# Fourteen more weight blocks as high and low halves, and a new order of L0's blocks, L3's exponentials and the lows, in a four-layer attention and feed-forward kernel on eight cores

## Chip, cores and metric

The kernel runs on all 8 cores of one Trainium2 chip, two batches of 64 rows (128 rows) on each; the cores don't talk to each other. The metric is the device time in microseconds of the slowest core for one execution. An engine's name in the profile: PE is TensorE, DVE VectorE, ACT ScalarE, POOL GpSimd, SP the engine that issues the DMAs.

## The reference, cut to what matters

```python
x = x + L0_xattn(layernorm(x), ctx)      # 1 head of 512: q = n@Wq+b, k = rms(ctx)@Wk+b, both RMS-normed; attends rms(ctx)
x = x + L0_ffn(layernorm(x))             # base + 28 experts of rank 8, top 2
x = x + L1_xattn(layernorm(x), ctx, mask)  # 32 query heads, 8 key/value heads of 128, rotary, @wo
x = x + L1_ffn(layernorm(x))             # one 512x512 weight from 4-bit values, plus bias
x = x + L2_xattn(layernorm(x), ctx, mask)  # 32 / 8 heads, q and k RMS-normed per head, @Wo
x = x + L2_ffn(layernorm(x))             # 4 experts of rank 16, top 2
x = x + L3_xattn(layernorm(x), ctx)      # 32 / 4 heads; keys and values from ctx and from x, @Wo
x = x + L3_ffn(layernorm(x))             # base + bias + 8 mixed experts of rank 16
# x, ctx: 16 x 64 x 512 float32; an attention: softmax(q k' * 128**-0.5 + mask) v @ wo
```

## The kernel before

Everything is float32 and stays in SBUF; the weights pass through once. They are cut into blocks of 512x512 (1 MB), in the order of the list STREAM (line 81), and loaded by SP into a ring of 10 slots (lines 326 to 356): a block's load is issued when the block ten places earlier has been used. PE multiplies each block with 128 rows, with the rows (or the context, or an attention output) as the stationary operand, four chunks of 128 rows of the weight.

A block is used in one of two ways. A plain ("native") block is read as float32 from the ring by `stream_raw` (line 1035, matmuls at line 1042): four matmuls, which the profile shows as eight records. A block in halves is first split: ACT copies it to a fp32r tile (`high_half`, line 381, two activations of 128x1024, line 390), DVE subtracts that from the block and writes the rest as fp32r in the place of the block (`low_w`, line 685, line 689), and `stream` (line 999) makes twelve fp32r matmuls: high by high (line 1024), low weights by high rows (line 1011), high weights by low rows (line 1017). There are 4 high areas (HIGH), so a block waits for the use of the one four splits back. The split of a block is asked for at a fixed step of a layer (SPLIT_AT, lines 110 to 114). Before, 23 blocks are in halves: queries 4 to 7 of L1, L2 and L3, keys of L2, keys and values of L3 from the context, outputs 4 to 6 of L2 and 4 to 7 of L3. An output block in halves also needs its rows split: ACT writes the high part, DVE the low one (`low_o`, line 894, line 899).

An attention layer (`attend`, one on each engine: ACT line 568, DVE line 877, PE line 1219) goes in 12 steps over 8 groups of 4 heads, each step holding work of five groups. At step i PE does the output of group i-4 (`output`, line 1250, matmuls at line 1261), query block i, with the scores of group i-2 inside it (`scores`, line 1221, lines 1236 and 1246), the turning of query i-1 (line 1110), the turning of the probabilities of group i-3 (line 1271) and output block i-4. From step 7 on the output and scores of the next group go inside the output block, after its second matmul. ACT copies what was turned out of PSUM (`copy_queries` line 442, `copy_probs` line 495), the output (`copy_o` line 503) and makes the exponential in place over `s_sb` (`exp_scores`, line 480). DVE masks the scores and subtracts their maximum (`shift_scores`, lines 887 to 892), sums and divides (`probabilities`, lines 903 to 909), and takes the query rows out of the bank (`take_rows`: rotary in L1, where POOL does the last add from group 4 on; head norms in L2, with ACT's square and root; a copy in L3). Each engine runs its list in order, so an instruction that waits holds up all behind it on its engine. There is one bank of scores, one of turned rows, one of turned probabilities, one for the sum over the output blocks, and two for the dense products (DENSE, line 119); the two output banks are `o_banks`.

The order of all this is written out by hand for each engine and layer. Between the layers PE turns the normed x (`turn_x`), of which ACT makes a plain copy `x32` and the high part, and DVE the low part (`low_x`). L0 (ACT lines 528 to 540, DVE lines 846 to 870, PE lines 1184 to 1207) has no groups. L1's feed-forward weight is made by DVE from 4-bit values in four pieces at steps 4 to 9 of L1 (`f1_scales`, `f1_nibbles`, `f1_weight`, lines 809 to 828). L3's keys and values have two parts, from the context and from x, of the same weights, which are loaded once for each part.

## Time and profile before

| what | us |
|---|---|
| three runs, median (lowest, highest) | 344.6 (324.05, 345.18) |
| profiled execution, its own time | 323.66 |
| its span on the slowest core (all cores) | 321.9 (320.3 to 321.9) |
| PE, DVE, ACT busy | 304.3, 188.8, 127.9 |
| moved by DMA | 71.89 MB |

The profile is of one execution, on its slowest core. The time of a run is the span plus what lies around it. PE's weight loads (PEld) overlap its matmuls. The modelled ends of matmuls overlap the next start, so the length of a piece of PE's work is read from start to start.

### The profile page before, as it was taken

To read this page: it belongs to the slowest core of one execution; us is meant where nothing else is said; L and a number is where in the kernel's file an instruction comes from. 1 tells how busy PE (TensorE), PEld (TensorE's weight loads), DVE (VectorE), ACT (ScalarE), POOL (GpSimd) and SP (SyncE) were. 2 spreads that over 40 slices of the span, in tenths; PEclk is the share of its full clock that TensorE was granted. 3 is DMA by queue.
4 is the path that set the end of the run, shared out by engine and by line. 5 is a ranking of instruction groups with operands and counts; after the bars stand their busy time and mean duration, and the time that the engine had idled before them with its cause. 6 is when DMAs were issued, how large, how long until landed. Compare 5 with 4: busy or idle time off the path is not lost.

```text
span 321.9 us, 3923 instructions; the slowest of 8 cores (320.3 to 321.9 us)
## 1 busy us (share of the span) xinstructions
PE 304.3 (95%) x1398; PEld 176.0 (55%) x1398; DVE 188.8 (59%) x317; ACT 127.9 (40%) x251; POOL 9.5 (3%) x15
## 2 busy tenths in 40 slices
PE   2999989989999999999999999998999999999995
PEld 2344544454556535544456665666444666677872
DVE  1204532799975582447678766764139987656631
ACT  3322212435412541464566654622246445435311
POOL 0000100000211001000000000000000000000010
PEclk9999999999999999999999999999999999999999
DMA  7999999999999566877747775624999646000000
GB/s 179 295 344 309 333 326 334 343 305 329 334 323 232 198 240 249 291 263 263 254 154 255 254 261 190 220 114 114 276 318 362 244 158 236 0 0 2 0 1 33
DMA packets 11967, 71.89 MB, mean 223 GB/s; under 512 B 1462, under 2 KB 2358, under 8 KB 3756
## 3 DMA queue, kind: packets, MB, share of 16 engines
q1 hardware_dynamic: 11792, 71.57, 66.6%
q8 instruction: 11, 0.18, 0.2%
q10 hardware_dynamic: 156, 0.08, 0.1%
q14 instruction: 8, 0.07, 0.1%
HBM read 71.38 MB, written 0.26 MB: 223 GB/s over the span
## 4 chain that ended last, share of the span: by engine, by line
PE 85%; DVE 5%; ACT 4%; issue 3%; DMA 1%; DVEq 0%; ACTq 0%
PE bank L1042 42%; PE bank L1017 7%; PE bank L1024 7%; PE bank L1011 7%; PE o_banks L1261 5%; PE bank L1110 5%; PE bank L1236 3%; PE bank L1246 2%; PE bank L1271 2%; PE bank L1173 1%; DMA identity<-in_ident 1%; ACT w_high L390 1%; DVE w_low L689 1%; PE bank L1166 1%; PE bank L1094 1%
## 5 line engine op out<-in xcount | busy, mean ns | idle before, releaser
L1042 PE MATMUL bank<-w_ring,oT 128*128 128x512 f32 x144 | 66.5, 597 | 0.1
L1042 PE MATMUL bank<-w_ring,l_rows 128*128 128x512 f32 x136 | 63.1, 601 | 2.1 <-ACT l_rows L438 1.6
L689 DVE TENSOR_TENSOR w_low<-w_ring,w_high 128x2048 fp32r<-128x2048 f32 x23 | 52.5, 2288 | 10.1 <-ACT w_high L390 10.0
L390 ACT ACTIVATE w_high<-w_ring 128x1024 fp32r<-128x1024 f32 x46 | 45.7, 1048 | 0.0
L1042 PEld LDWEIGHTS bank<-w_ring,oT 128*128 128x128 f32 x144 | 25.6, 190 | 25.6 <-issue 24.4
L1042 PEld LDWEIGHTS bank<-w_ring,l_rows 128*128 128x128 f32 x136 | 24.1, 190 | 27.2 <-issue 24.8
L442 ACT ACTIVATE qT<-bank 128x512 f32<-128x512 f32 x25 | 14.8, 592 | 46.3 <-PE bank L1110 46.2
L484 ACT ACTIVATE s_sb<-s_sb 128x256 f32<-128x256 f32 (+1 forms) x24 | 11.7, 488 | 30.2 <-DVE s_sb L892 30.1
L1110 PEld LDWEIGHTS bank<-identity,rows 128*128 128x128 f32 x128 | 15.8, 141 | 12.0 <-issue 9.0
L1042 PE MATMUL bank<-w_ring,cT 128*128 128x512 f32 x48 | 22.1, 592 | 0.0
L1261 PE MATMUL o_banks<-pT,v 64*128 64x256 f32 (+1 forms) x96 | 19.6, 413 | 2.4 <-ACT pT L495 2.4
L406 ACT ACTIVATE small<-small 128x1 f32<-128x1 f32 (+1 forms) x21 | 6.2, 297 | 34.5 <-DVE small L699 30.5
L1110 PE MATMUL bank<-identity,rows 128*128 128x128 f32 x128 | 19.3, 273 | 0.4 <-DVE rows L741 0.4
L1261 PEld LDWEIGHTS o_banks<-pT,v 64*128 64x128 f32 (+1 forms) x96 | 10.8, 186 | 15.2 <-issue 8.2
L903 DVE TENSOR_REDUCE small<-s_sb 128x4 f32<-128x256 f32 (+1 forms) x24 | 12.2, 508 | 10.2 <-ACT s_sb L484 8.2
L712 DVE TENSOR_TENSOR x<-bank,x 128x512 f32<-128x512 f32 x8 | 5.5, 691 | 19.7 <-PE bank L1166 10.5
L503 ACT ACTIVATE oT<-o_banks 128x512 f32<-128x512 f32 x17 | 10.1, 592 | 14.6 <-PE o_banks L1261 14.6
L1017 PE MATMUL bank<-w_high,xT_lo 128*128 128x512 f32 x48 | 15.5, 414 | 0.0
L1024 PE MATMUL bank<-w_high,xT_hi 128*128 128x512 f32 x48 | 14.7, 427 | 0.0
L909 DVE TENSOR_TENSOR probs<-s_sb,small 128x256 f32<-128x256 f32 (+1 forms) x24 | 13.7, 569 | 0.8
L495 ACT ACTIVATE pT<-bank 128x256 f32<-128x256 f32 (+3 forms) x28 | 12.0, 428 | 5.0 <-PE bank L1148 2.2
L1011 PE MATMUL bank<-w_low,xT_hi 128*128 128x512 f32 x48 | 13.9, 400 | 0.0
(148 smaller groups left out, 366.9 us busy)
## 6 DMA issues: line engine op xcount, KB each, us to landing
w_ring<-in_w SPq DMA_DIRECT2D x64, 1024.0 KB, 7.6
packed<-in_packed SPq DMA_DIRECT2D x1, 512.0 KB, 25.5
up_F<-in_upF SPq DMA_DIRECT2D x2, 256.0 KB, 18.7
bias_F<-in_biasF SPq DMA_DIRECT2D x2, 256.0 KB, 21.6
gate_w<-in_gF SPq DMA_DIRECT2D x1, 504.0 KB, 20.3
up_F<-in_upF SPq DMA_DIRECT2D x1, 448.0 KB, 24.6
x<-in_x SPq DMA_DIRECT2D x1, 256.0 KB, 3.5
l_rows<-in_ctx SPq DMA_DIRECT2D x1, 256.0 KB, 3.8
```

The source lines that it names most:

```text
L390: nc.scalar.activation(high_area(n)[:, half], ring[n % RING][:, half], ACT.Copy).then_inc(w_hi, 1)
L442: nc.scalar.activation(dst, src, ACT.Copy, scale=scale).then_inc(turn_free, 1)
L495: nc.scalar.activation(pT[n % 2][0:rows_, 0:width], pt_bank[0:rows_, 0:width], ACT.Copy, scale=scale).then_inc(pt_ready, 1)
L689: nc.vector.tensor_tensor(low_area(n), ring[n % RING][:, :], high_area(n).bitcast(F32), ALU.subtract).then_inc(w_lo, 1)
L903: chain(nc.vector.tensor_reduce(sm, sv, AX_X, ALU.add))
L909: nc.vector.tensor_tensor(dst, sv, rc.unsqueeze(2).to_broadcast([P, 4, w]), ALU.mult).then_inc(p_ready, 1)
L1011: yield nc.tensor.matmul(dst, lhs(c)[0], wlo[:, c, :], start=False, stop=last and not low and c == KC - 1)
L1017: yield nc.tensor.matmul(dst, lhs(c)[1], whi[:, c, :], start=False, stop=last and bool(low) and c == KC - 1)
L1024: nc.tensor.matmul(dst, lhs(c)[0], whi[:, c, :], start=first and c == 0, stop=False)
L1042: ins = nc.tensor.matmul(dst, lhs(c), w[:, c, :], start=first and c == 0, stop=last and c == KC - 1)
L1110: ins = nc.tensor.transpose(dst, part, ident)
L1261: ins_ = nc.tensor.matmul(o_by_batch[:, b, :], of_b, p_[keys, b * 256:(b + 1) * 256] if wide else p_[keys, 0:256], start=True, stop=True)
```

## The change

- Fourteen more blocks are used in halves: outputs 4 to 6 of L1; both value blocks of L2; the keys and values of L3 for x; queries 1 to 3 and outputs 0 to 3 of L3. L3's keys and values for x use the loaded and split blocks of the context's part, which are no longer loaded a second time. 37 blocks are then used in halves, of 35 splits. L2's values go to `o_banks` and have semaphores of their own; they leave DENSE.
- L0's key block comes before its query block, in STREAM, DENSE, TURNS and on all three engines; the scores of L0 go inside L1's key block 0.
- F0's middle is turned inside its base block; the turning of L1's keys 1 moves to L1's step 0, on PE and ACT.
- Output 0 of each layer goes inside query block 4, behind its fifth matmul, and the scores of that step behind the seventh.
- L3's exponentials: the scale goes into the keys' copy; DVE gives only the negated maximum, and ACT makes four activations per group from the bank, each with its own maximum as bias and its own sum. PE's next scores of L3 then wait for the exponential (s_exp) in place of the shift.
- Lows are made later: in L1 behind the probabilities of the step; those of L2's keys 1 and values 0 and 1 behind the layer norms and key norms between L1 and L2; in L3 two a step, one before the output's low and the scores, one behind the probabilities.

```diff
@@ -68,8 +68,6 @@
             out.append((lay, "q", i))
-        if lay == "L3" and i == 0:
-            out += [("L3", "k", "x"), ("L3", "v", "x")]
@@ -78,53 +76,59 @@
-STREAM = [("L0", "q"), ("L0", "k"), ("L1", "k", 0), ("L1", "k", 1), ("L1", "v", 0), ("F0", "base"), ("L1", "v", 1)] + layer_blocks("L1")
+STREAM = [("L0", "k"), ("L0", "q"), ("L1", "k", 0), ("L1", "k", 1), ("L1", "v", 0), ("F0", "base"), ("L1", "v", 1)] + layer_blocks("L1")
...
-    return block[:2] if block[0] == "L3" and block[1] != "q" and block[1] != "o" else block
+    return block[:2] if block[2:] in (("ctx",), ("x",)) else block
...
-PLAIN_QUERIES = 4
-SPLIT_OUTPUTS = {"L1": (), "L2": (4, 5, 6), "L3": (4, 5, 6, 7)}
+PLAIN_QUERIES = {"L0": 1, "L1": 4, "L2": 4, "L3": 1}
+SPLIT_OUTPUTS = {"L1": (4, 5, 6), "L2": (4, 5, 6), "L3": tuple(range(GROUPS))}
...
     if block[1] == "q":
-        return block[0] == "L0" or block[2] < PLAIN_QUERIES
+        return len(block) == 2 or block[2] < PLAIN_QUERIES[block[0]]
...
         return block[2] not in SPLIT_OUTPUTS[block[0]]
-    return block[1] == "base" or block[2:] == ("x",) or block[0] in ("L0", "L1") or block[:2] == ("L2", "v")
+    return block[1] == "base" or block[0] in ("L0", "L1")
...
-SPLIT_AT = {("L1", i_): ("L1", "q", i_ + 2) for i_ in range(PLAIN_QUERIES - 2, GROUPS - 2)}
-SPLIT_AT.update({(lay_, i_): (lay_, "q", i_ + PLAIN_QUERIES) for lay_ in ("L2", "L3") for i_ in range(GROUPS - PLAIN_QUERIES)})
-SPLIT_AT.update({(lay_, g_): (lay_, "o", g_) for lay_ in ("L2", "L3") for g_ in (4, 5, 6)})
-SPLIT_AT.update({("L1", 8): ("L2", "k", 0), ("L1", 9): ("L2", "k", 1), ("L2", 8): ("L3", "k", "ctx"), ("L2", 9): ("L3", "v", "ctx")})
-SPLIT_AT["L3", 8] = ("L3", "o", 7)
+SPLIT_AT = {("L1", i_): ("L1", "q", i_ + 2) for i_ in range(2, 6)}
+SPLIT_AT.update({("L2", i_): ("L2", "q", i_ + 4) for i_ in range(4)})
+SPLIT_AT.update({("L2", i_): ("L2", "o", i_) for i_ in (4, 5, 6)})
+SPLIT_AT.update({("L3", 1): ("L3", "q", 4), ("L3", 2): ("L3", "o", 0), ("L3", 3): ("L3", "q", 5), ("L3", 8): ("L3", "o", 7)})
+SPLIT_FIRST = {4: ("L3", "o", 1), 5: ("L3", "o", 2), 6: ("L3", "o", 3), 7: ("L3", "o", 5)}
+SPLIT_LAST = {4: ("L3", "q", 6), 5: ("L3", "q", 7), 6: ("L3", "o", 4), 7: ("L3", "o", 6)}
+SPLIT_AT.update({("L1", g_ + 2): ("L1", "o", g_) for g_ in (4, 5, 6)})
+SPLIT_AT.update({("L1", 9): ("L2", "k", 0), ("L1", 10): ("L2", "k", 1), ("L1", 11): ("L2", "v", 0), ("L2", 8): ("L3", "k", "ctx"), ("L2", 9): ("L3", "v", "ctx")})
...
-DENSE = [b_ for b_ in STREAM if b_[1] in ("k", "q", "v")]
...
+VALUES = [("L2", "v", 0), ("L2", "v", 1)]
+DENSE = [b_ for b_ in STREAM if b_[1] in ("k", "q", "v") and b_ not in VALUES]
...
+X_BLOCKS = [("L3", "k", "x"), ("L3", "v", "x")]
+DENSE[DENSE.index(("L3", "q", 1)):DENSE.index(("L3", "q", 1))] = X_BLOCKS
...
-TURNS = [("x", 0), ("L0", "q"), ("L0", "k"), ("x", 1), ("L1", "k", 0), ("L1", "k", 1), ("x", 2)]
+TURNS = [("x", 0), ("L0", "k"), ("L0", "q"), ("x", 1), ("L1", "k", 0), ("x", 2), ("L1", "k", 1)]
@@ -454,11 +463,15 @@
                 for i, (b, place) in enumerate(l3_rows(j)):
-                    ins = nc.scalar.activation(dst[:, :, b, place], src[:, :, i * S:(i + 1) * S], ACT.Copy)
+                    ins = nc.scalar.activation(dst[:, :, b, place], src[:, :, i * S:(i + 1) * S], ACT.Copy, scale=float(HD) ** -0.5)
...
                 use = (lay, "v", j)
+                if use in VALUES:
+                    act.wait_ge(v_full, nth(VALUES, use))
+                    nc.scalar.activation(v[LAYERS.index(lay)][:, j * D:(j + 1) * D], o_banks[:, j * D:(j + 1) * D], ACT.Copy).then_inc(v_copied, 1)
+                    return
@@ -480,7 +493,12 @@
                 sv = s_sb[:, 0:width]
-                if total is None:
+                if use[0] == "L3":
+                    for j in range(4):
+                        part = slice(j * P, (j + 1) * P)
+                        ins = nc.scalar.activation(s_sb[:, part], score_bank[:, part], ACT.Exp, bias=mx[:, j:j + 1], accum_out=sm[:, j:j + 1])
+                    ins.then_inc(s_exp, 1)
+                elif total is None:
@@ -525,18 +543,19 @@
+            act.wait_ge(k_biased, 1)
+            nc.scalar.activation(squares[:, :], l0_rows_of("k"), ACT.Square, accum_out=ss0["k"]).then_inc(squared, 1)
+            act.wait_ge(squared, 2)
+            root(r0["k"], ss0["k"], 1.0 / D, eps6, root_l0)
+            act.wait_ge(rows_ready, nth(ROWS, ("L0", "k")))
...
             nc.scalar.activation(l0_rows_of("q"), dense_bank[DENSE.index(("L0", "q")) % 2][:, :], ACT.Copy).then_inc(rows_ready, 1)
-            act.wait_ge(rows_ready, 1)
+            act.wait_ge(rows_ready, nth(ROWS, ("L0", "q")))
...
             nc.scalar.activation(squares[:, :], l0_rows_of("q"), ACT.Square, accum_out=ss0["q"]).then_inc(squared, 1)
-            act.wait_ge(squared, 2)
+            copy_turned(("L0", "q"), qT[0][:, :], turn_bank[:, :])
+            act.wait_ge(squared, 3)
...
             root(r0["q"], ss0["q"], 1.0, eps_q, root_l0)
-            copy_turned(("L0", "q"), qT[0][:, :], turn_bank[:, :])
-            act.wait_ge(k_biased, 1)
-            nc.scalar.activation(squares[:, :], l0_rows_of("k"), ACT.Square, accum_out=ss0["k"]).then_inc(squared, 1)
-            act.wait_ge(squared, 3)
-            root(r0["k"], ss0["k"], 1.0 / D, eps6, root_l0)
@@ -585,15 +604,23 @@
                         continue
-                    if lay != "L1" and LAG_O <= i < GROUPS:
+                    if lay == "L3" and LAG_O <= i < GROUPS:
...
                         copy_o((lay, i - LAG_O))
-                        if lay == "L2":
-                            square_heads((lay, "q", i))
+                        high_w(at(*SPLIT_FIRST[i]))
...
                         copy_probs((lay, i - LAG_P), width)
-                        if lay == "L2":
-                            norm_heads((lay, "q", i))
+                        if i == GROUPS - 1:
+                            copy_o((lay, i + 1 - LAG_O))
+                        high_w(at(*SPLIT_LAST[i]))
+                        continue
+                    if lay == "L2" and LAG_O <= i < GROUPS:
...
@@ -617,10 +644,15 @@
                         copy_o((lay, i - LAG_O))
+                    if lay == "L1" and i == 0:
+                        turned_keys("L1", 1)
...
                     if lay == "L3" and i == 0:
+                        high_w(at("L3", "q", 1))
+                        high_w(at("L3", "q", 2))
...
                         copy_queries((lay, 0))
+                        high_w(at("L3", "q", 3))
@@ -637,7 +669,7 @@
-            ffn(F0, lambda: turned_keys("L1", 1))
+            ffn(F0)
@@ -888,6 +922,9 @@
                         src = sv
+                    if wide:
+                        nc.vector.tensor_reduce(mx, src, AX_X, ALU.max, negate=True).then_inc(s_shift, 1)
+                        return
@@ -900,7 +937,8 @@
                     dve.wait_ge(s_exp, nth(SCORES, use))
-                    chain(nc.vector.tensor_reduce(sm, sv, AX_X, ALU.add))
+                    if not wide:
+                        chain(nc.vector.tensor_reduce(sm, sv, AX_X, ALU.add))
@@ -910,6 +948,17 @@
                     lead = i < (LAG_O if lay == "L2" else 2)
+                    if lay == "L3" and LAG_O <= i < GROUPS:
+                        if i > LAG_O:
+                            low_w(at(*SPLIT_LAST[i - 1]))
+                        low_o((lay, i - LAG_O))
+                        shift_scores((lay, i - LAG_S))
+                        take_rows((lay, "q", i))
+                        probabilities((lay, i - LAG_S))
+                        low_w(at(*SPLIT_FIRST[i]))
+                        if i == GROUPS - 1:
+                            low_o((lay, i + 1 - LAG_O))
+                        continue
@@ -924,34 +973,38 @@
                             probabilities((lay, i + 1 - LAG_S))
+                        if i == GROUPS and wide:
+                            low_w(at(*SPLIT_LAST[i - 1]))
...
                         continue
-                    if lay == "L1" and not lead and i < GROUPS and not (lay == "L1" and i == LAG_S):
-                        for n in split_in(lay, i):
-                            low_w(n)
...
                         shift_scores((lay, i - LAG_S))
+                    if wide and i == 0:
+                        low_x(6)
...
                         take_rows((lay, "q", i))
-                    if i == 1:
-                        low_x({"L1": 2, "L2": 4, "L3": 6}[lay])
+                    if i == 1 and not wide:
+                        low_x({"L1": 2, "L2": 4}[lay])
...
                     if wide and i == 0:
+                        low_w(at("L3", "q", 1))
...
                         take_rows(("L3", "k", "x"))
+                        low_w(at("L3", "q", 2))
...
                         ins.then_inc(dense_free[n % 2], 1)
-                        for n in split_in(lay, i):
-                            low_w(n)
+                        low_w(at("L3", "q", 3))
+                    if lay == "L1" and i == GROUPS:
+                        low_w(at("L1", "o", 5))
...
                         probabilities((lay, i - LAG_S))
-                    if lay == "L1" and i == LAG_S or wide and LAG_S <= i < LAG_O:
+                    if lay == "L1" and LAG_S <= i < GROUPS - 1 or wide and LAG_S <= i < LAG_O:
@@ -961,13 +1014,15 @@
                         f1_weight(i - 8)
-                    if i >= GROUPS:
+                        low_o((lay, i + 1 - LAG_O))
...
                         f1_nibbles(i - 6)
+                    if lay == "L1" and i == GROUPS - 1:
+                        low_o((lay, 4))
@@ -976,10 +1031,13 @@
             layer_norm(3)
+            low_w(at("L2", "k", 1))
...
             layer_norm(4)
+            low_w(at("L2", "v", 0))
...
             take_rows(("L2", "k", 1))
+            low_w(at("L2", "v", 1))
@@ -1079,10 +1137,16 @@
                 n = DENSE.index(use)
-                w = STREAM.index(use)
+                w = at(*(use[:2] + ("ctx",) if use in X_BLOCKS else use))
...
+            def values_ctx(j):
...
+                if j == 0:
+                    pe.wait_ge(o_copied, nth(OUTS, last_group("L1")))
+                stream(o_banks[:, j * D:(j + 1) * D], at(*VALUES[j]), ctx_rows, True, True).then_inc(v_full, 1)
@@ -1181,19 +1245,22 @@
             spread_row(1, spread["bk"]).then_inc(rows_spread, 1)
-            q_bank, k_bank = bank_free(("L0", "q")), bank_free(("L0", "k"))
+            k_bank, q_bank = bank_free(("L0", "k")), bank_free(("L0", "q"))
+            pe.wait_ge(feat_turned, 1)
+            stream_raw(k_bank, at("L0", "k"), lambda c: oT[0][:, c, :], True, True).then_inc(dense_full, 1)
...
             stream_raw(q_bank, at("L0", "q"), lambda c: xT32[:, c, :], False, True, ready=plain_of(0)).then_inc(dense_full, 1)
-            pe.wait_ge(feat_turned, 1)
-            stream_raw(k_bank, at("L0", "k"), lambda c: oT[0][:, c, :], True, True).then_inc(dense_full, 1)
-            turn_rows(("L0", "q"))
+            turn_rows(("L0", "k"))
...
             pe.wait_ge(ctx_plain, 1)
-            dense_ctx(("L1", "k", 0), {2: lambda: turn_rows(("L0", "k"))})
-            pe.wait_ge(turn_free, nth(TURNS, ("L0", "k")))
...
+            def scores_l0():
+                pe.wait_ge(turn_free, nth(TURNS, ("L0", "q")))
+                for c in range(KC):
+                    ins = nc.tensor.matmul(score_bank[:, 0:P], qT[0][:, c * P:(c + 1) * P], qT[1][:, c * P:(c + 1) * P],
+                                           start=c == 0, stop=c == KC - 1)
+                ins.then_inc(s_full, 1)
...
+            dense_ctx(("L1", "k", 0), {0: lambda: turn_rows(("L0", "q")), 2: scores_l0})
@@ -1209,9 +1276,7 @@
             pe.wait_ge(x_added, 1)
-            base(F0, False)
-            turn_rows(("L1", "k", 1))
-            turn_middle(F0)
+            base(F0, False, {2: lambda: turn_middle(F0)})
@@ -1229,7 +1294,7 @@
-                            pe.wait_ge(s_shift, SCORES.index(use))
+                            pe.wait_ge(s_exp, SCORES.index(use))
@@ -1271,26 +1338,28 @@
-                    if 0 <= i - LAG_O and i < GROUPS:
+                    if LAG_O < i < GROUPS:
...
                         inside = {2 if wide else 0: lambda: scores(i - LAG_S)} if i >= LAG_S else {}
-                        if i < PLAIN_QUERIES:
+                        if i == LAG_O:
+                            inside = {0: lambda: output(0), 2: lambda: scores(i - LAG_S)}
+                        if i < PLAIN_QUERIES[lay]:
...
                         else:
-                            dense((lay, "q", i), x_rows, phase if i == PLAIN_QUERIES else None, inside)
+                            dense((lay, "q", i), x_rows, phase if i == PLAIN_QUERIES[lay] else None, inside)
...
-                        dense_x(("L3", "k", "x"), phase)
+                        dense(("L3", "k", "x"), x_rows, phase)
...
                         turn_rows(("L3", "q", 0))
-                        dense_x(("L3", "v", "x"), phase)
+                        dense(("L3", "v", "x"), x_rows)
...
                         turn_rows(("L3", "k", "x"))
-                    if lay == "L2" and i == 0:
-                        turn_rows(("L2", "k", 1))
+                    if lay != "L3" and i == 0:
+                        turn_rows((lay, "k", 1))
...
                     if lay == "L2" and i in VALUE_STEPS:
-                        dense_ctx((lay, "v", VALUE_STEPS.index(i)))
+                        values_ctx(VALUE_STEPS.index(i))
```

## Rows read from the trace of the kernel before

**Rows 1.** the page's busy time by engine

```profile
PE 304.3 (95%) x1398; PEld 176.0 (55%) x1398; DVE 188.8 (59%) x317; ACT 127.9 (40%) x251; POOL 9.5 (3%) x15
```

**Rows 2.** windows of core 1: L2 from step 4, L3 from step 2

```profile
162.00:210.00 48.00, 47.70 (x277) 29.94 (x278) 34.25 (x57) 27.56 (x55) 0.00 (x0) 1.00 0.65 228
244.00:268.00 24.00, 23.20 (x142) 15.49 (x142) 21.70 (x26) 10.36 (x16) 0.00 (x0) 1.00 0.67 253
```

**Rows 3.** PE's timeline in L3: start us, us, what (start to start counts)

```profile
268.13 3.60 PE L1042 MATMUL bank<-w_ring,oT 128*128 128x512 f32 x8
271.57 1.03 PE L1261 MATMUL o_banks<-pT,v 128*128 128x256 f32 x4
...
280.75 1.03 PE L1261 MATMUL o_banks<-pT,v 128*128 128x256 f32 x4
...
305.98 1.10 PE L1024 MATMUL bank<-w_high,oT_hi 128*128 128x512 f32 x4
...
308.78 2.89 PE L1173 MATMUL bank<-cT_hi 128*128 128x512 f32 x12
```

**Rows 4.** DVE's timeline, a step of L3

```profile
276.09 0.69 DVE L892 TENSOR_TENSOR s_sb<-bank,small 128x512 f32<-128x512 f32 x1
...
277.58 0.69 DVE L903 TENSOR_REDUCE small<-s_sb 128x4 f32<-128x512 f32 x1
...
280.34 2.29 DVE L689 TENSOR_TENSOR w_low<-w_ring,w_high 128x2048 fp32r<-128x2048 f32 x1 [1.14 <-ACT w_high L390]
```

**Rows 5.** groups by line, ACT's small activations with and without a bias column

```profile
L406 ACT ACTIVATE small<-small 128x1 f32<-128x1 f32 (+1 forms) x21 | 6.2, 297 | 34.5 <-DVE small L699 30.5 <-DVE small L748 3.9
...
L407 ACT ACTIVATE small<-small 128x1 f32<-128x1 f32 (+1 forms) x21 | 4.3, 204 | 0.7
```

**Rows 6.** ACT's timeline: L0's exponential with its sum, then a step of L3

```profile
30.07 0.31 ACT L486 ACTIVATE s_sb<-s_sb 128x128 f32<-128x128 f32 x1 [4.31 <-DVE s_sb L866]
30.29 0.19 ACT L486 ACTIVATION_READ_ACCUMULATOR s_sb<-s_sb 128x1 f32 x1
...
276.81 0.63 ACT L484 ACTIVATE s_sb<-s_sb 128x512 f32<-128x512 f32 x1 [3.58 <-DVE s_sb L892]
...
278.31 2.00 ACT L390 ACTIVATE w_high<-w_ring 128x1024 fp32r<-128x1024 f32 x2
```

**Rows 7.** PE's timeline in L0, with its wait

```profile
31.05 0.33 PE L1200 MATMUL bank<-identity,s_sb 128*128 128x128 f32 x1 [0.39 <-DVE s_sb L869]
```

**Rows 8.** PE's timeline at F0's experts

```profile
44.89 1.95 PE L1166 MATMUL bank<-up_F,pT 112*128 112x512 f32 x4 [0.83 <-ACT pT L495]
```

**Rows 9.** PE's and DVE's timeline in L1, steps 3 and 4

```profile
69.27 0.70 PE L1261 MATMUL o_banks<-pT,v 64*128 64x256 f32 x4 [0.81 <-ACT pT L495]
...
74.25 0.66 PE L1110 MATMUL bank<-identity,rows 128*128 128x128 f32 x4 [0.43 <-DVE rows L741]
75.25 0.44 PE L1271 MATMUL bank<-identity,probs 128*128 128x128 f32 x2 [0.34 <-DVE probs L909]
...
66.36 4.49 DVE L689 TENSOR_TENSOR w_low<-w_ring,w_high 128x2048 fp32r<-128x2048 f32 x2
```

**Rows 10.** DVE's timeline at L1's end

```profile
104.38 0.42 DVE L887 SCALAR_TENSOR_TENSOR s_sb<-bank,m 128x256 f32<-128x256 f32 x1
...
124.50 0.69 DVE L712 TENSOR_TENSOR x<-bank,x 128x512 f32<-128x512 f32 x1 [4.09 <-PE bank L1042]
```

**Rows 11.** PE's, DVE's and ACT's timeline in L2, steps 2 to 5

```profile
147.97 1.13 PE L1042 MATMUL bank<-w_ring,l_rows 128*128 128x512 f32 x2 [0.49 <-DVEq L753]
...
162.30 0.70 PE L1261 MATMUL o_banks<-pT,v 64*128 64x256 f32 x4 [0.80 <-ACT pT L495]
...
166.05 2.29 DVE L689 TENSOR_TENSOR w_low<-w_ring,w_high 128x2048 fp32r<-128x2048 f32 x1
...
170.43 0.38 ACT L495 ACTIVATE pT<-bank 128x256 f32<-128x256 f32 x1
```

**Rows 12.** PE's timeline in L3, output 0

```profile
253.12 1.13 PE L1261 MATMUL o_banks<-pT,v 128*128 128x256 f32 x4 [0.80 <-ACT pT L495]
```

25 lines of the change are left out of this document (18 added, 7 removed).

## Prediction

> **What bounds the kernel now.** I read the page's share of busy time first: PE works through 95% of the span [rows 1]. The table by windows came next, for what DVE and ACT do in a stretch and for the granted clock, which is 1.00 [rows 2]. So I priced the work on PE, then went through PE's timeline for the gaps, then through DVE's and ACT's where the change loads them. On PE a plain weight block (eight records of 128x512) takes 271.57 - 268.13 = 3.44 us; a block in halves (twelve records) takes 308.78 - 305.98 = 2.80 us; a whole step of L3 (output, query in halves, plain output block) takes 280.75 - 271.57 = 9.18 us [rows 3]. One block put in halves gives PE 0.64 us, and costs ACT two halves (2.00 us) and DVE one low (2.29 us, its next starts 2.2 us behind it) [rows 4, 6]. DVE and ACT have room on the average (59% and 40% [rows 1]), but they serve PE through chains: scores, maximum, exponential, sum, probabilities, turning, output. A low put into such a chain can cost more than PE saves.
>
> **The change part by part.** The whole credit is 14 blocks x 0.64 = 9.0 us, plus the PE waits below that the new order removes. I go through it by stages, replaying the order of each engine's instructions with the durations of the rows; what DVE or ACT can't follow is taken off.
>
> 1. **L0.** Keys first lets DVE's bias, ACT's square and the root of the keys run under the query block, and the scores go into L1 key block 0 ahead of its last chunk. The probabilities come about 0.8 us earlier, so the 0.39 us wait before the turned probabilities goes [rows 7]; PE's own work is the same. Its first blocks run at half the later rate in either order; the first weight block is wanted at 11.8 in place of 13.5, 10 us behind its issue. Gain 0.4 (bounds -0.4, if PE waits as long again elsewhere, and 0.8).
> 2. **F0.** experts_up waited 0.83 for pT, since ACT copied the turned keys 1 first [rows 8]. Now the middle is turned inside the base block and those keys (a turn of 0.43 on PE) move behind L1's first query block. L1 starts 1.2 us earlier and pays 0.43 there. Net 0.8 (0 to 0.8): the probabilities copy of 0.4 fits into the 1.1 us that are left of the base block.
> 3. **L1 up to step 7.** PE waits 0.81 (pT), 0.43 (rows) and 0.34 (probs) around step 4 [rows 9]. The wait for pT is covered by five records, because output 0 goes inside query block 4. The other two come from two lows in a row, 4.49 us, ahead of scores 1 [rows 9]; the second now follows the probabilities, and DVE has probabilities 1 ready at 73.4 where PE asks at 73.5. Replayed, output block 0 starts at 73.8 in place of 75.5, even with the 0.43 of the moved turn. Counting that turn here, gain 1.7, so items 2 and 3 together are 1.2 + 1.7 = 2.9 (1.5 to 3.1).
> 4. **L1's tail.** Outputs 4 to 6 in halves promise 1.9. But DVE, from the scores 6 at 104.38 [rows 10] (0.5 later now, with an output's low ahead of them), does shift 1.3, low 2.2, probabilities 1.0, F1's half 1.3, low of the output 0.7, low 2.3 and then the shift of 7: exp 7 ends near 115.5. ACT copies output 6 only behind it, at 116.0, where PE would be ready at 114.65: 1.4 us idle; then pT 7 stands behind the high halves of L2's keys, another 0.55. The add behind the last output block starts near 123.8 in place of 124.50 [rows 10]. The order of step 8 and 9 on DVE is written out, so the lows can't move aside. Gain 0.7 (-0.8 to 1.9).
> 5. **L1 to L2.** Three lows (keys 1, values 0 and 1; 6.7 us) go between the layer norms and the keys' norms. PE turns those rows at times when there was 0.4 to 0.8 us of slack; the replay leaves 0.0 to 0.5, so I take nothing off. If that cover is missed by one low's remainder it costs up to 0.8.
> 6. **L2's start.** Two value blocks 1.3; the values go to o_banks, so query 2 no longer waits 0.49 for a bank of query 1; output 0 inside query 4 covers 0.80 [rows 11]. PE would be 3.0 ahead at output block 0. But DVE can't follow that far: its low of query 7 moves only from 166.05 [rows 11] to 163.9. Behind it come the low itself 2.2, the shift of scores 2 1.3, ACT's exponential 0.4, its query copy 0.5 and pT 1, which starts at 168.3 in place of 170.43 [rows 11] and is there at 168.7. Output block 0 ends at 167.75, so PE idles 0.95. Gain 2.05 (0.7 to 3.0); afterwards DVE, busy 34.25 of 48 us there [rows 2], that is 6.1 us of each step of 8.5, catches up.
> 7. **L3.** Nine blocks x 0.64 = 5.8, plus the wait of 0.80 for pT [rows 12]: 6.6. Per group DVE loses the subtraction (0.69) and the sum (0.69) [rows 4] and gets a second low. The exponential becomes four pieces with their own bias and sum. No row shows an Exp with bias and sum from PSUM. From below: 128x128 with a sum takes 0.31 + 0.19, the second starting 0.22 behind the first [rows 6]; a bias held in a column adds 297 - 204 = 0.09 (L406 against L407) [rows 5]; engine instructions overlap by about 0.1. So a piece is 0.37 and four with the last read 1.6 us, against 0.63 [rows 6]. From above: nothing overlaps, 0.59 each, 2.4. Taken 1.6, the nearer rows.
>    DVE's cycle is then two lows 4.4, output low 0.6, maximum 0.7, wait 1.65, reciprocal and product 0.8: 8.15 us, under PE's 9.18 - 0.64 = 8.54. So the steps hold, but scores now wait for the previous exponential to end (s_exp, not s_shift), with ACT's highs and copies queued between. Replayed: scores 1 wait 0.75, output 1 waits 0.65 for pT 1, output 4 0.25, scores 7 0.1 and output 6 0.25: 2.0 us. 5.8 + 0.8 - 2.0 = 4.6, of which the replay leaves 4.5 (1.0 to 6.6). The weights are in time: two blocks (2 MB) fewer are loaded; and the ring slot of query 6 opens only when the second use of the keys is done (about 233), 25 us before ACT wants it.
>
> The Trainium skill ("ScalarE: Activation LUTs", section on what ACT_TABLE_LOAD costs) says that each column operand adds about 93 ns to an ACTIVATE, and that neighbours overlap by about 93 ns; by its figures the piece is 0.38 us as an estimate, and the sum would stay. Another rule speaks against the change ("TensorE: Matmul & The Clock Gate", peak-current limiter): once three cores of a die run dense matmuls the clock falls to 13/16. By it, as an estimate, every matmul would last 16/13 as long, before and after alike, and the 3.2% below would stay. The granted clock of 1.00 in windows in which PE is busy 47.70 of 48 us [rows 2] doesn't agree.
>
> **Sum.** 0.4 + 2.9 + 0.7 + 2.05 + 4.5 = 10.5 us. The profiled execution took 323.66 us (span 321.9 and 1.8 around it); 323.7 - 10.5 = 313.2 us, 3.2% less. The three runs shown are 324.05, 344.6 and 345.18: the profiled one is like the lowest, and its rows can't say why the median is 6.5% above it. An execution like that median would, by the same share, come to 333.5; my number is for one like the profile.
>
> **Rivals.**
> - **A. PE gets it all.** DVE and ACT keep up: 9.0 + 0.39 + 0.83 + 1.58 + 0.49 + 0.80 + 0.80 = 13.9 us, 309.8 us. For it: DVE at 59%. Against: DVE is already busy 21.70 of 24 us in L3's first steps [rows 2], where a low per step comes on top. Chance 0.15.
> - **B. DVE is the bound of L3 and of the tails.** With durations end to end (2.29 + 2.29 + 0.69 + 0.69 + 0.18 + 0.69 and 1.9 for the exponential) the cycle is 8.75 us, over PE's 8.54; waits of the first steps stay and L3 gives 2.0, L1's tail 0: gain 7.3, 316.4 us; if L2 gives only 0.7 as well, gain 6.0, 317.7. Chance 0.24.
> - **C. The exponentials turn it slower.** Place: ACT between maximum and probabilities, eight times. With a piece of p us the DVE cycle is 6.5 + 4p; it decides from p = 0.5, and at p = 0.84 the gain of 10.5 is eaten (8 x 4 x 0.33). At p = 1.0 it costs 16 us: 329 us. Against it are 0.31 and 0.19. Chance 0.05.
> - **Forecast**, 311 to 315.5: 0.56.
>
> A change of about 2% (6.5 us, to 317.2) is what a measurement of this kernel tells from none. Faster by more: the forecast 0.56, A 0.15 and two thirds of B 0.16 make 0.87, of which I give 0.05 back for an order misread; 0.82; within: 0.14; slower: 0.04 (most of C). The likeliest case's own range is 308.5 to 319; since the same kernel's runs lie up to 6.5% apart I let the range reach to 337, which is 333.5 with the same slack.
>
> **What would show it.** Blocks in halves at 2.80 in L2's values, L3's keys and queries 1 to 3, 62 w_ring loads in place of 64, 35 lows in place of 23. No wait for pT at output 0 of any layer; output 6 of L1 late by over 1 us behind copy and exponential; the first two L3 steps with waits of 0.6 to 0.8 behind ACT; steps 5 to 7 of L3 8.5 us long; the four pieces spanning 1.5 to 1.7 us. Wrong would be: L3 steps of 8.8 or more (B), pieces of 0.5 (toward C), no PE idle in L1's tail (A), or a loss at the start from the key-first order.

## The result, and the profile after

The changed kernel takes 311.4 us (median of 310.92, 311.19, 311.61 and 314.18). The ratio to the kernel before is 0.9593, 95% interval 0.948 to 0.9705; timed once more beside other runs it was 0.9662 (0.9613 to 0.971). The prediction said 313.2 us and 3.2% less. The ratios and the experiments' times leave out six slow executions: 344.6, 345.18 and 344.94 us of the kernel before, and 371.94, 362.63 and 312.42 us in experiments 5, 6 and 10; in the third, fourth and fifth of these the cores of one die had a mean granted clock of 0.82 to 0.91.

The profiled execution took 311.19 us, its span is 309.4 where before it was 321.9. The page's busy line, and its two groups for the splitting of weights:

```profile
PE 293.8 (95%) x1454; PEld 185.8 (60%) x1454; DVE 207.2 (67%) x320; ACT 157.3 (51%) x331; POOL 11.5 (4%) x15
...
L722 DVE TENSOR_TENSOR w_low<-w_ring,w_high 128x2048 fp32r<-128x2048 f32 x35 | 79.8, 2286 | 3.8 <-ACT w_high L399 3.1
L399 ACT ACTIVATE w_high<-w_ring 128x1024 fp32r<-128x1024 f32 x70 | 70.0, 1054 | 1.0 <-DMA w_ring<-in_w 0.9
```

Beside [rows 1], PE lost 10.5 us of work, DVE gained 18.4 and ACT 29.4, and PE's share stayed at 95%. Of the 12.5 us that the span lost, 10.5 is PE's work and 2.0 its idle time. There are 35 lows, as forecast. The table by windows, over the stretches of [rows 2]:

```profile
162.00:210.00 48.00, 47.25 (x259) 29.29 (x257) 33.62 (x55) 24.01 (x48) 0.00 (x0) 1.00 0.45 170
244.00:268.00 24.00, 23.49 (x147) 18.55 (x147) 20.46 (x23) 19.39 (x48) 0.00 (x0) 1.00 0.54 189
```

L3 begins 7.2 us earlier in the changed kernel, so the second stretch does not hold the same steps as before. In it ACT's busy time went from 10.36 to 19.39 of 24 us, and DVE's fell from 21.70 to 20.46 although it holds six lows in place of four: the subtraction and the sum are gone. PE's timeline:

```profile
5.22 0.59 PE L1190 MATMUL bank<-identity,bias_F 6*128 6x6 f32 x4 [5.22 <-DMA identity<-in_ident]
...
9.51 1.91 PE L1186 MATMUL bank<-bias_F,identity 6*128 6x512 f32 x2
11.35 6.62 PE L1100 MATMUL bank<-w_ring,oT 128*128 128x512 f32 x8
17.90 1.12 PE L1186 MATMUL bank<-bias_F,identity 6*128 6x512 f32 x2
...
29.61 0.27 PE L1267 MATMUL bank<-identity,s_sb 128*128 128x128 f32 x1
...
41.96 1.88 PE L1230 MATMUL bank<-up_F,pT 112*128 112x512 f32 x4
...
66.99 0.70 PE L1328 MATMUL o_banks<-pT,v 64*128 64x256 f32 x4
...
70.83 3.60 PE L1100 MATMUL bank<-w_ring,oT 128*128 128x512 f32 x8
...
111.32 1.17 PE L1082 MATMUL bank<-w_high,oT_hi 128*128 128x512 f32 x4 [1.14 <-ACT oT_hi L521]
...
113.77 0.70 PE L1328 MATMUL o_banks<-pT,v 64*128 64x256 f32 x4 [0.59 <-DVE oT_lo L936]
...
163.63 0.70 PE L1328 MATMUL o_banks<-pT,v 64*128 64x256 f32 x4 [0.58 <-ACT pT L513]
...
239.06 1.09 PE L1301 MATMUL bank<-kT,qT 128*64 128x128 f32 x16 [0.61 <-ACT s_sb L499]
...
251.43 1.13 PE L1328 MATMUL o_banks<-pT,v 128*128 128x256 f32 x4 [0.51 <-ACT pT L513]
...
260.08 1.02 PE L1328 MATMUL o_banks<-pT,v 128*128 128x256 f32 x4
...
268.62 1.02 PE L1328 MATMUL o_banks<-pT,v 128*128 128x256 f32 x4
```

The waits of [rows 7], [rows 8], [rows 9], [rows 11] and [rows 12] are gone. Five smaller ones stand in other places, 3.4 us together. L3's step is 268.62 - 260.08 = 8.54 us, as forecast (9.18 in [rows 3]).

DVE adds each stage's sum to x, and from one such add to the next a stage can be measured whatever the start was (this is how all runs below are read):

| stage | before | after | less | forecast |
|---|---|---|---|---|
| first PE instruction | 5.67 | 5.22 | 0.45 | 0 |
| to the add behind L0 | 27.46 | 26.42 | 1.04 | 0.4 |
| to the add behind F0 | 13.75 | 12.24 | 1.51 | 2.9, with L1 |
| to L1's output block 0 (PE, 75.52 before) | 28.64 | 26.95 | 1.69 | |
| to the add behind L1 | 48.98 | 48.71 | 0.27 | 0.7 |
| to the add behind L2 (213.95; 206.72) | 89.45 | 87.18 | 2.27 | 2.05 |
| F2 (222.99; 215.76) | 9.04 | 9.04 | 0 | 0 |
| to the add behind L3 (308.98; 296.52) | 85.99 | 80.76 | 5.23 | 4.5 |

The rest, 12.9 us, is the same; the sum is 12.46 us in place of 10.5.

### The profile page after: what moved, and what is told of

Its sections match the earlier page's. It is cut to its first block, busy times and chain, and to the rows that moved or that the text cites. A ratio compares the mean times of both kernels' runs of the same rounds, so it can differ in the third digit from the quotient of the medians.

```text
span 309.4 us, 4128 instructions; the slowest of 8 cores (307.2 to 309.4 us)
## 1 busy us (share of the span) xinstructions
PE 293.8 (95%) x1454; PEld 185.8 (60%) x1454; DVE 207.2 (67%) x320; ACT 157.3 (51%) x331; POOL 11.5 (4%) x15
## 4 chain that ended last, share of the span: by engine, by line
PE 87%; ACT 4%; DVE 3%; issue 3%; DMA 1%; DVEq 0%; ACTq 0%
PE bank L1100 32%; PE bank L1075 10%; PE bank L1069 10%; PE bank L1082 9%; PE bank L1174 5%; PE o_banks L1328 5%; PE bank L1311 3%; PE bank L1301 3%; PE bank L1338 2%; PE bank L1237 1%; DMA identity<-in_ident 1%; PE bank L1158 1%; PE bank L1230 1%; PE bank L1186 1%; ACT s_sb L499 1%
## 5 line engine op out<-in xcount | busy, mean ns | idle before, releaser
L722 DVE TENSOR_TENSOR w_low<-w_ring,w_high 128x2048 fp32r<-128x2048 f32 x35 | 79.8, 2286 | 3.8 <-ACT w_high L399 3.1
L399 ACT ACTIVATE w_high<-w_ring 128x1024 fp32r<-128x1024 f32 x70 | 70.0, 1054 | 1.0 <-DMA w_ring<-in_w 0.9
L1100 PE MATMUL bank<-w_ring,l_rows 128*128 128x512 f32 x96 | 45.1, 601 | 1.6 <-ACT l_rows L447 1.6
L1100 PE MATMUL bank<-w_ring,oT 128*128 128x512 f32 x88 | 43.2, 633 | 0.0
L1100 PEld LDWEIGHTS bank<-w_ring,oT 128*128 128x128 f32 x88 | 16.9, 203 | 18.5 <-issue 18.2
L1069 PE MATMUL bank<-w_low,oT_hi 128*128 128x512 f32 x56 | 18.4, 418 | 0.0
L1328 PEld LDWEIGHTS o_banks<-pT,v 64*128 64x128 f32 (+1 forms) x96 | 10.7, 186 | 12.5 <-issue 6.4
L1082 PE MATMUL bank<-w_high,oT_hi 128*128 128x512 f32 x56 | 16.4, 414 | 1.1 <-ACT oT_hi L521 1.1
L1075 PE MATMUL bank<-w_high,oT_lo 128*128 128x512 f32 x56 | 15.4, 396 | 0.0
L1100 PE MATMUL bank<-w_ring,cT 128*128 128x512 f32 x32 | 14.8, 592 | 0.0
L1069 PEld LDWEIGHTS bank<-w_low,xT_hi 128*128 128x128 f32 x68 | 12.6, 188 | 3.2 <-issue 0.7
```

The costliest lines, as they stand in the source:

```text
L399: nc.scalar.activation(high_area(n)[:, half], ring[n % RING][:, half], ACT.Copy).then_inc(w_hi, 1)
L722: nc.vector.tensor_tensor(low_area(n), ring[n % RING][:, :], high_area(n).bitcast(F32), ALU.subtract).then_inc(w_lo, 1)
L1069: yield nc.tensor.matmul(dst, lhs(c)[0], wlo[:, c, :], start=False, stop=last and not low and c == KC - 1)
L1075: yield nc.tensor.matmul(dst, lhs(c)[1], whi[:, c, :], start=False, stop=last and bool(low) and c == KC - 1)
L1082: nc.tensor.matmul(dst, lhs(c)[0], whi[:, c, :], start=first and c == 0, stop=False)
L1100: ins = nc.tensor.matmul(dst, lhs(c), w[:, c, :], start=first and c == 0, stop=last and c == KC - 1)
```

## Experiments

All start from the changed kernel unless it is said otherwise. "L1", "L2", "L3" below are the times between adds: 75.66, 87.18 and 80.76 us in the changed kernel (from the adds behind F0, L1 and F2).

**1. L3's exponentials in the old form.**

```diff
-    for j in range(4): ... activation(s_sb[:, part], score_bank[:, part], ACT.Exp, bias=mx[:, j:j + 1], accum_out=sm[:, j:j + 1])
+    activation(sv, sv, ACT.Exp, scale=scale)   # DVE subtracts before it and sums behind it
```

> The changed kernel with L3's exponentials in the old form: subtraction, one Exp over 128x512, sum on DVE; scores released by the subtraction. All 14 blocks stay in halves. Theory (the pieces only trade ACT for DVE): DVE's cycle in L3 becomes 4.4 + 0.6 + 0.65 + 0.65 + 0.6 + 0.15 + 0.65 + 0.2 + 0.65 = 8.55 us in place of 8.08, just at PE's 8.54; the wait of 0.61 before scores 1 goes. L3 moves by -0.6 to +0.8 us, the whole 309 to 312 us. Rival (the pieces are what lets the second low fit): DVE's cycle is 9.2, output 1 and each of the five steps behind it pay 0.6 to 0.7, the whole is 3.5 us or more longer, 314 to 316. Rival C reversed (the pieces hurt): L3 is 1.5 us or more shorter.

Measured: 313.6 us, ratio 0.9662 (0.9591 to 0.9734), L3 82.66, so 1.90 more. DVE's timeline, a step of it (the product with the reciprocals and the next one):

```profile
261.28 0.69 DVE L938 TENSOR_TENSOR probs<-s_sb,small 128x512 f32<-128x512 f32 x1
261.89 4.48 DVE L717 TENSOR_TENSOR w_low<-w_ring,w_high 128x2048 fp32r<-128x2048 f32 x2
...
269.98 0.69 DVE L938 TENSOR_TENSOR probs<-s_sb,small 128x512 f32<-128x512 f32 x1
```

PE's timeline, its two waits there:

```profile
252.61 1.13 PE L1319 MATMUL o_banks<-pT,v 128*128 128x256 f32 x4 [1.56 <-ACT pT L508]
...
278.69 1.13 PE L1319 MATMUL o_banks<-pT,v 128*128 128x256 f32 x4 [1.30 <-ACT pT L508]
```

DVE runs without a gap, 8.70 us a step, over PE's 8.54, and PE waits 1.56 us at output 1 and 1.30 at output 4. The theory missed: the cycle is 0.15 us longer than worked out, and while the 0.61 at scores 1 goes, new waits take its place. The rival that was written down for this run missed too: it had a cycle of 9.2 us and 3.5 us or more. That the cycle comes near rival B's 8.75 us is chance, since B reached it with the pieces, by other terms, and this kernel has no pieces.

**2. L1's outputs 4 to 6 plain.**

```diff
-SPLIT_OUTPUTS = {"L1": (4, 5, 6), ...
+SPLIT_OUTPUTS = {"L1": (), ...
```

> The changed kernel with outputs 4, 5 and 6 of L1 plain again, with no low of theirs and no low of the attention's outputs on DVE. Theory (the lows delay the exponential of group 7, so that most of 3 x 0.64 = 1.92 us is lost in waits): the waits of 1.14 and 0.59 us in L1's tail go, PE works 1.92 longer, the sum behind L1 is 0.2 to 0.7 later: whole 311.5 to 312. Rival (the halves give their 1.92 us and the idle is there in any form): 1.9 us later or more, 313.

Measured: 311.8 us, ratio 0.9642 (0.9555 to 0.9728), L1 75.48. The waits in the tail go and PE works longer, and L1 is not 0.2 to 0.7 longer but 0.18 shorter. That difference is small: a stage that no edit touches differs by up to 0.24 us between these profiles (L2 in experiment 8). As ordered, these three blocks in halves bring nothing.

**3. L3's outputs 0 to 3 plain**, and **4. the same with the old exponentials.**

```diff
-SPLIT_OUTPUTS = {..., "L3": tuple(range(GROUPS))}
+SPLIT_OUTPUTS = {..., "L3": (4, 5, 6, 7)}
```

> The changed kernel with outputs 0 to 3 of L3 plain again; the exponentials stay in pieces. Theory (PE is the bound of L3): PE works 4 x 0.64 = 2.56 us longer, of which the waits at output 1 and later (0.5 to 0.7) come back: 1.9 to 2.6 us longer, with steps of 9.18 us at groups 0 to 3. Rival B (DVE is the bound, so that these four blocks bring little): under 1.0 us longer.

> The changed kernel with outputs 0 to 3 of L3 plain and the exponentials in the old form: with the two runs that undo one of these alone it closes a square (80.76 us from the sum behind F2 to the sum behind L3 with both, 82.66 without the pieces, 82.49 without the four halves). Theory (the pieces are worth something only where DVE has the second low): 82.2 to 82.6, as without the halves alone. Rival (pieces and halves add up, each worth its 1.7 to 1.9 us): 84.4.

Measured: 313.4 us, ratio 0.9692 (0.9604 to 0.9779), L3 82.49; and 312.1 us, 0.9653 (0.9573 to 0.9734), L3 81.52. The square:

| L3, us | pieces | one exponential |
|---|---|---|
| outputs 0 to 3 in halves | 80.76 | 82.66 |
| plain | 82.49 | 81.52 |

Both expectations missed in this square. With plain outputs the pieces cost 0.97 us: scores 1 waits 0.60 for them, and not at all in the other run; I have not traced the other 0.37. With the halves they gain 1.90. The four halves gain 1.73 with pieces and cost 1.14 without. Together the two edits are worth 0.76 of L3's 5.23 us; the other 4.47 are the five blocks of keys, values and queries (5 x 0.64 = 3.2), the wait of 0.80 at output 0 [rows 12], and 0.47 that I have not traced.

**5. The pieces alone in the kernel before.** Its edit is that of experiment 1 the other way, with the keys' copy scaled.

> The kernel before with nothing changed but L3's exponentials in four pieces with bias and sum, the scale of the scores moved into the copy of the keys, and scores released by the exponential. Theory: PE's work stays, steps of 9.18 us stay, DVE is relieved of 1.2 us a step that nothing waits for, so from the sum behind F2 to the sum behind L3 85.99 us in the kernel before stay within -0.8 (the wait of 0.80 at output 0) and +0.6 (scores waiting for the pieces). Rival (the pieces alone bring a good part of L3's 5.2 us): 84 us or less. Rival C (they cost): 87.5 or more.

Measured: 324.0 us, ratio 1.0004 (0.9971 to 1.0038), L3 86.26, 0.27 more than before and inside the theory's bounds. The wait of 0.80 at output 0 stays.

**6. Every piece computed twice.**

```diff
+    for j in range(4): ... activation(squares[:, part], score_bank[:, part], ACT.Exp, bias=mx[:, j:j + 1], accum_out=ss[:, j:j + 1])
     for j in range(4): ...
```

> The changed kernel with each of L3's four exponential pieces computed twice, first into an unused area, then as in the kernel: 1.37 us more between maximum and probabilities. Theory: DVE's cycle becomes 8.08 + 1.37 = 9.45 us, over PE's 8.54, so DVE and ACT bound L3: 0.9 x 5 steps plus 1.4 at two of the first steps, 7.3 us longer (5.5 to 9). Rival (the recorded slack of DVE, 3.7 us a step, takes it): under 3 us longer. Rival C as it was priced (8 x 4 x 0.34): 11 us longer.

Measured: 324.7 us, ratio 1.0015 (0.9974 to 1.0056), L3 94.62, 13.86 more. The cycle of DVE is 9.47 us as worked out, but the price is near twice mine. PE waits eight times in L3, 10.97 us in all, where the changed kernel waits 1.12. Two waits between the steps in the middle are 0.69 and 0.64, near what the cycle gives; the theory was short at the first and last steps, where six waits of 1.03 to 2.08 stand. And PE's clock fell twice. Three of the waits:

```profile
239.96 1.09 PE L1304 MATMUL bank<-kT,qT 128*64 128x128 f32 x16 [2.00 <-ACT s_sb L502]
...
256.61 1.13 PE L1331 MATMUL o_banks<-pT,v 128*128 128x256 f32 x4 [2.03 <-ACT pT L516]
...
285.03 1.51 PE L1331 MATMUL o_banks<-pT,v 128*128 128x256 f32 x4 [2.08 <-ACT pT L516]
```

The clock fell behind the first and the third of them and stayed at 1.00 behind the second. The windows around the second fall (the granted clock is the third number from the right):

```profile
282.00:284.00 2.00, 0.95 (x5) 0.43 (x3) 0.00 (x0) 2.00 (x13) 0.00 (x0) 1.00 0.00 0
284.00:286.00 2.00, 0.97 (x4) 0.75 (x4) 1.93 (x3) 0.98 (x3) 0.00 (x0) 0.91 0.00 0
286.00:288.00 2.00, 2.00 (x16) 1.53 (x16) 1.83 (x2) 1.42 (x2) 0.00 (x0) 0.50 0.05 8
288.00:290.00 2.00, 2.00 (x12) 1.39 (x9) 0.69 (x1) 1.07 (x2) 0.00 (x0) 0.74 0.00 0
```

PE had stood idle for 2.08 us, and then ran at half its clock: the sixteen score matmuls took 1.98 us in place of 1.09. The two stretches lose 1.7 us each (for this one 0.18 + 1.00 + 0.52). Waits 9.85 and clock 3.4 make 13.3 of the 13.86.

**7. The changed kernel once more, and two moves in DVE's order in L1's tail.**

```diff
 # step 8:  f1_weight(0); low_o(5)
+           shift_scores(7)
            low_w(o6)
 # step 9:
-           shift_scores(7); probabilities(7); f1_weight(1); low_o(6)
+           probabilities(7); low_o(6); f1_weight(1)
```

> The changed kernel once more, as the mark for the three beside it. Any theory: 311 us, the same stage times as in its first profile (75.66 us from the sum behind F0 to the sum behind L1, 80.76 us from the sum behind F2 to the sum behind L3), within 0.1 us each; what moves between two executions is the start, by up to 0.5 us, as PE waits for the identity's DMA.

> The changed kernel with two of DVE's instructions in L1's tail moved: the shift of scores 7 stands ahead of the low of output 6's weights, and the low of the attention's output 6 ahead of F1's second half. Theory (the exponential of group 7, late behind that low, holds up ACT's copy of output 6 and the turning of 7): the waits of 1.14 and 0.59 us both go, 1.5 us less from the sum behind F0 to the sum behind L1 (75.66 to 74.2), the whole near 309.7 us. Rival (the tail is bound by DVE's sum of work, so the low of output 6, now later, makes PE wait in its place): under 0.5 us.

Measured: 311.7 us (L1 75.59, L2 87.23, L3 80.72: between the two profiles of this kernel stages repeat to 0.07 us); and 309.9 us, ratio 0.9586 (0.9561 to 0.961), with L1 73.86, 1.80 less. PE's timeline in this tail:

```profile
110.62 1.09 PE L1087 MATMUL bank<-w_high,oT_hi 128*128 128x512 f32 x4
...
112.64 0.70 PE L1333 MATMUL o_banks<-pT,v 64*128 64x256 f32 x4 [0.23 <-ACT pT L513]
```

The wait of 1.14 is gone and 0.59 became 0.23. No run makes one of the two moves alone, so their shares stay open. Against experiment 2, where no output low stands on DVE at all, this is 1.62 us less: so the three blocks in halves bring most of the 1.9 that they promised once these two instructions stand elsewhere.

**8. L0's query block first again.**

> The changed kernel with L0's blocks in the order of before (query first, scores behind L1's key block 0); F0, the moved turn and everything later as changed. Theory (the keys' block can start 2.1 us before the query's, and PE's matmuls reach their later rate the earlier for it): from PE's first instruction to the turned L0 probabilities 25.4 us as in before, in place of 24.4, so 1.0 longer. Rival (the recorded gain there was chance of the execution): 0.4 or less longer, the wait of 0.39 that the prediction named. If it is 1.0 or more, the rest of the unpredicted 1.4 us at the start is the earlier DMA of the identity (0.45).

Measured: 314.0 us, ratio 0.9717 (0.9658 to 0.9776). From PE's first instruction to the turned probabilities it takes 25.00 us, against 24.39 and 24.44: 0.6 longer, between the two expectations. What varies is the first weight block, 5.81 to 6.75 us over all profiles (6.21 here, 6.62 and 6.67 there). Without that block it is 18.79 us in all three profiles with the query first (the kernel before and experiment 5 among them), and 17.76 to 17.78 in the eleven with the key first. So the order is worth 1.02 us, not 0.4. Why the first block varies no run shows.

**9. L2's values plain, in the same banks.**

```diff
-    stream(o_banks[...], at(*VALUES[j]), ctx_rows, True, True)
+    stream_raw(o_banks[...], at(*VALUES[j]), lambda c: cT32[:, c, :], True, True)
```

> The changed kernel with L2's two value blocks plain again, in the same banks; their two highs and lows go. Theory (DVE's chain sets when output 1 of L2 can start): PE arrives at output block 0 1.28 us later, of which the wait of 0.58 for pT 1 comes back, so 0.7 to 0.9 longer from the sum behind L1 to the sum behind L2 (87.18 us in the changed kernel). Rival (DVE, freed of two lows of 2.2 us, hands over pT 1 earlier too, or the wait has other grounds): 1.3 us longer with the wait gone, or nothing.

Measured: 314.0 us, ratio 0.9727 (0.9674 to 0.978), L2 88.52, 1.34 more, and the wait of 0.58 at output 1 is still there. So my theory of this wait fell, and so did the rival's detail that it goes. ACT's and DVE's timelines a step ahead of it, first in the changed kernel, then here:

```profile
154.15 0.60 ACT L451 ACTIVATE qT<-bank 128x512 f32<-128x512 f32 x1 [2.50 <-PE bank L1174]
155.64 0.69 DVE L781 TENSOR_REDUCE small<-rope_b 128x4 f32<-128x512 f32 x1 [0.83 <-ACT rope_b L491]
...
155.35 0.60 ACT L451 ACTIVATE qT<-bank 128x512 f32<-128x512 f32 x1 [3.27 <-PE bank L1171]
156.84 0.69 DVE L780 TENSOR_REDUCE small<-rope_b 128x4 f32<-128x512 f32 x1 [1.14 <-ACT rope_b L491]
```

In both DVE stands idle for the squares of a query's rows. ACT makes them behind a copy that waits for PE's turning, and that turning comes 1.2 us later here, so all behind it comes 1.2 us later too.

**10. Three more lows behind the shift or maximum that stood behind them**, and **11. the first four pieces ahead of ACT's copy of query 1.**

```diff
 # L2 step 3 -> 4, L3 step 1 -> 2, L3 step 3 -> 4
-    low_w(...)
     shift_scores(...)
+    low_w(...)
```

> The changed kernel with the two moves of the shift-7 experiment and three more lows moved behind the maximum that stood behind them: in L2 the low of query 7 behind the shift of scores 2, in L3 the low of query 4 behind the maximum of scores 0 and that of query 5 behind the maximum of scores 2. Work and data stay the same. Theory (each low of 2.2 us ahead of a maximum whose scores are ready is what PE waits for a step later): the 0.58 us at output 1 of L2, the 0.61 at scores 1 and the 0.51 at output 1 of L3 go: from the sum behind L1 to the sum behind L2 86.6 in place of 87.2, from the sum behind F2 to the sum behind L3 79.6 in place of 80.7; with L1's tail (73.9) the whole is 3.4 us shorter than the changed kernel, 308.2 us. Rival (the exponentials or ACT's queue set these waits, not the lows): L2 and L3 as in the changed kernel, 309.9 us.

> The kernel with all the DVE moves, and ACT's four exponential pieces of group 0 in L3 ahead of its copy of query 1. Theory (the maximum was ready at 233.2 there, and the pieces began only at 234.80, behind a copy that waits for PE's turn): the last wait of L3's first steps, 0.61 us at scores 1, goes, 79.35 us from the sum behind F2 to the sum behind L3 in place of 79.96, all other stages as with the DVE moves alone (73.87 and 86.55); the whole 3.9 to 4.0 us shorter than the changed kernel, 307.5 us, ratio 0.95 to the kernel before. Rival (the copy of query 1, now behind the pieces, is what scores 1 wait for instead): 79.9.

Measured for the lows: 307.8, 308.6 and 311.4 us (expected 308.2), ratio 0.9587 (0.9506 to 0.9668), L2 86.55, L3 79.96. The waits at output 1 of L2 and of L3 are gone, the 0.61 at scores 1 stayed, so L3 missed its 79.6. Both lows of L3 were moved in one run, so their shares of the 0.80 are not separated. ACT's timeline shows why the wait at scores 1 stayed:

```profile
234.31 0.60 ACT L451 ACTIVATE qT<-bank 128x512 f32<-128x512 f32 x1 [2.40 <-PE bank L1186]
234.80 0.36 ACT L499 ACTIVATE s_sb<-bank,small 128x128 f32<-128x128 f32 x1
```

The maximum was there at 233.2, but the pieces stand behind a copy that waits for PE. With the pieces ahead of it, L3 is 79.43 (expected 79.35), L1 73.86, L2 86.55; 308.2 us (expected 307.5), ratio 0.9491 (0.944 to 0.9541). This version is 3.8 us shorter than the changed kernel by its stages (1.80 + 0.63 + 1.33), with the same matmuls, lows and highs.

## Why the prediction was right, and where it was not

- **The number.** The stages gave 12.46 us where 10.5 was forecast, and 311.4 us is at the near edge of the forecast's 311 to 315.5. Every step but step 4 gave its term or more, and 0.45 of the gain is chance of the start.
- **The credit, 14 x 0.64 = 9.0, is right**, as two numbers show: L3's steps are 8.54 us (9.18 before), and two blocks made plain cost 1.34 us in experiment 9. 35 lows at 2.286 us did the splitting. PE's busy time fell by more, 10.5 us: 0.66 of the rest is step 1's, and the remainder I have not traced.
- **Step 1 (L0), 0.4, was mis-sized: 1.02** by experiment 8. The step said that PE's work is the same at half the rate in either order. It is not: a bias row of two 6x512 matmuls now stands behind the first weight block, where it takes 1.05 us (17.90 to 18.95) and not half of 3.55 (9.95 to 13.50 before, four of them; now two take 1.84). That is 0.66, and the wait of 0.39 makes 1.05. Another 0.45 us came from the identity's DMA, which lands by chance.
- **Steps 2 and 3, 2.9, came to 3.2**: 1.51 up to the add behind F0, where L1 was to start 1.2 earlier, and 1.69 up to L1's output block 0, as forecast (1.7). PE doesn't wait there.
- **Step 4 (L1's tail) had both places right** (1.14 of idle behind ACT's copy of output 6, 0.59 before output 7; forecast 1.4 and 0.55), and 0.27 for 0.7. The first chain is the one that was forecast. For the second the step named pT 7 behind the high halves; in the changed kernel's timelines that copy ends at 113.36 us, and DVE's low of output 6, behind F1's second half, only at 113.62:

```profile
112.98 0.38 ACT L513 ACTIVATE pT<-bank 128x256 f32<-128x256 f32 x1
...
112.93 0.69 DVE L936 TENSOR_TENSOR oT_lo<-o_banks,oT_hi 128x512 fp32r<-128x512 f32 x1
```

  The words "the lows can't move aside" were too strong: experiment 7 moves the shift ahead of a low, and the low of output 6's rows ahead of F1's second half, and gets 1.80.
- **Step 5 (L1 to L2), nothing taken off, is right.** F1 takes 7.70 us from add to add before and after (124.50 to 132.20 and 119.54 to 127.24), and no new wait of PE stands there.
- **Step 6 (L2), 2.05, came to 2.27**: PE was 2.95 ahead at output block 0 and gave back 0.58, not 0.95. But the reason given, that DVE can't follow that far, fell. In experiment 9 PE comes 1.3 us later and waits just as long. The chain starts at PE's own query block and keeps its distance from it. What made it too long was a low ahead of the shift of scores 2, which the step had named in that chain; experiment 10 moves it, and the wait is gone.
- **Step 7 (L3), 4.5, came to 5.23.** The term that was mis-sized is the waits, 2.0, and a little the four pieces that they come from. ACT's timeline of the changed kernel:

```profile
237.42 0.36 ACT L499 ACTIVATE s_sb<-bank,small 128x128 f32<-128x128 f32 x1
237.66 0.20 ACT L499 ACTIVATION_READ_ACCUMULATOR s_sb<-bank,small 128x1 f32 x1
237.76 0.37 ACT L499 ACTIVATE s_sb<-bank,small 128x128 f32<-128x128 f32 x1
...
238.79 2.02 ACT L399 ACTIVATE w_high<-w_ring 128x1024 fp32r<-128x1024 f32 x2
```

  A piece is 0.37 as worked out, and the next begins 0.34 behind it. The four with the last read end at 238.91, 1.49 us behind the first start, where 1.6 was forecast; ACT's next instruction starts after 1.37. The waits are 0.61 at scores 1 and 0.51 at output 1, where 0.75 and 0.65 were forecast, and the 0.6 forecast for output 4, scores 7 and output 6 is not there: 1.12 in place of 2.0. 5.8 + 0.8 - 1.12 would be 5.5; 0.25 of it I have not traced. DVE's cycle is 8.09 us (forecast 8.15). The Trainium skill ("ScalarE: Activation LUTs", section on what ACT_TABLE_LOAD costs) gives 280 ns and 0.833 ns for each element to an activation with its bias in a column. For 128 elements that is 0.39 us as an estimate, and not quite the 0.38 that the prediction worked out; the trace agrees nearly, with 0.37.
- **Rival A** (309.8) is out by 3.4 us of waits. With experiment 11 PE does get most of it: 3.8 us less. **Rival B** is out for the changed kernel, whose DVE cycle of 8.09 us is under PE's 8.54; its own terms add up to 8.73, not 8.75. DVE does bound L3 when the pieces are taken out (8.70), but L3 then still gives 3.3 us, not 2.0. **Rival C** is out at pieces of 0.34. Its deciding point of 0.5 was not run. With every piece made twice, its formula (8 x 4 x the part over 0.5, here 2 x 0.34) gives 5.8 us; it was 13.9, of which 3.4 is the clock, and six of the waits, 1.03 to 2.08 us, are longer than the 0.7 a step that the formula gives.
- The mean granted clock was 1.00 on all eight cores of the profiled execution, with PE 95% busy on the slowest. That is its level of 2.4 GHz. The Trainium skill ("TensorE: Matmul & The Clock Gate", peak-current limiter) has a clock of 13/16 once three cores of a die run dense matmuls; this execution does not agree.

## What to carry to other kernels

When a helper engine gets one more long operation, its place in that engine's order decides more than its length: lows of 2.2 us that stood ahead of a shift or maximum cost PE 1.80 us in L1 (with a second move), 0.63 in L2 and 0.80 in L3 (two lows together), though DVE was idle for a third of the span. Moving five instructions of DVE and the first pieces on ACT was worth 3.8 us. Two edits can need each other: the pieces alone lose 1.0 us (in the kernel before 0.27, hardly more than a stage differs by anyway) and the second low alone 1.1, together they gain 0.8, so undo them one by one and both at once before saying what either is worth. And ask of a wait whether it is anchored to a helper's load or to the waiting engine's own earlier work; an experiment that shifts the latter tells, as number 9 did.
